# Per-head variances and the scaling of values on GpSimd instead of VectorE, in the node stage of a graph layer

### Which function is being tuned?

```
xn  = layernorm(x)                                   # 6250 x 256
k, v = xn @ Wk.T, xn @ Wv.T                          # 8 heads x 64, means taken out through the weights
k  = k * rsqrt(mean(k*k over a head) + eps)          # 16 variances a node: 8 of keys, 8 of values
v  = v * rsqrt(mean(v*v over a head) + eps)
dots[h] = k[h].T @ v[h]                              # summed over all nodes
h   = xn @ W                                         # the table for the graph attention
```

### What does the change do?

GpSimd gets its own program in the node stage. `variances` becomes five in-place halving additions over `sq` and one more into `var`, each waiting for the one before; the multiplication into `vs` follows for the tile before. VectorE keeps the reciprocal and the product of the two factors. `kstd` gets two buffers.

```diff
-        kstd = sb("kstd", [TP, 2 * MH])
+        kstd = sb("kstd", [TP, 2, 2 * MH])
...
             def invert(i):
                 v.wait_ge(kstd_ready, i + 1)
-                v.reciprocal(kvr[:, :], kstd[:, :]).then_inc(kvr_ready, 1)
-
-            def scale_values(i):
-                k = i % 2
+                if i >= 1:
+                    v.wait_ge(scl_ready, i)
+                v.reciprocal(kvr[:, :], kstd[:, i % 2, :]).then_inc(kvr_ready, 1)
+
+            def scale(i):
                 v.wait_ge(kvr_ready, i + 1)
+                if i >= 1:
+                    v.wait_ge(vs_ready, i)
                 v.tensor_tensor(scl[:, :], kvr[:, 0:MH], kvr[:, MH:2 * MH], ALU.mult).then_inc(scl_ready, 1)
-                v.wait_ge(scl_ready, i + 1)
-                if i >= 2:
-                    v.wait_ge(dt_done, i - 1)
-                v.tensor_tensor(vs[:, k, :].rearrange("p (h f) -> p h f", f=MF),
-                                vc[:, k, :].rearrange("p (h f) -> p h f", f=MF),
-                                bc(scl[:, :].unsqueeze(2), [TP, MH, MF]), ALU.mult).then_inc(vs_ready, 1)
...
-            def variances(i):
-                v.wait_ge(kv_copied, 4 * i + 4)
-                v.tensor_reduce(var[:, :], sq[:, i % 2, :].rearrange("p (h f) -> p h f", f=MF), axis=AX.X, op=ALU.add).then_inc(var_ready, 1)
...
                 if i >= 2:
-                    scale_values(i - 2)
+                    scale(i - 2)
...
-                if i >= 1:
-                    variances(i - 1)
...
+        @block.gpsimd
+        def _(pool):
+            def variances(i):
+                pool.wait_ge(kv_copied, 4 * i + 4)
+                if i >= 1:
+                    pool.wait_ge(kstd_ready, i)
+                q = sq[:, i % 2, :].rearrange("p (h f) -> p h f", f=MF)
+                for n, half in enumerate((32, 16, 8, 4, 2)):
+                    if n:
+                        pool.wait_ge(halved, 5 * i + n)
+                    pool.tensor_tensor(q[:, :, 0:half], q[:, :, 0:half], q[:, :, half:2 * half], ALU.add).then_inc(halved, 1)
+                pool.wait_ge(halved, 5 * i + 5)
+                pool.tensor_tensor(var[:, :], q[:, :, 0], q[:, :, 1], ALU.add).then_inc(var_ready, 1)
+
+            def values(i):
+                k = i % 2
+                pool.wait_ge(scl_ready, i + 1)
+                if i >= 2:
+                    pool.wait_ge(dt_done, i - 1)
+                pool.tensor_tensor(vs[:, k, :].rearrange("p (h f) -> p h f", f=MF),
+                                   vc[:, k, :].rearrange("p (h f) -> p h f", f=MF),
+                                   bc(scl[:, :].unsqueeze(2), [TP, MH, MF]), ALU.mult).then_inc(vs_ready, 1)
+
+            for i in range(NT):
+                variances(i)
+                if i >= 1:
+                    values(i - 1)
+            values(NT - 1)
...
             def heads(i):
                 act.wait_ge(var_ready, i + 1)
-                act.activation(kstd[:, :], var[:, :], ACT.Sqrt, bias=g.eps[0:TP, :], scale=1.0 / MF).then_inc(kstd_ready, 1)
+                if i >= 2:
+                    act.wait_ge(kvr_ready, i - 1)
+                act.activation(kstd[:, i % 2, :], var[:, :], ACT.Sqrt, bias=g.eps[0:TP, :], scale=1.0 / MF).then_inc(kstd_ready, 1)
```

More of the change, by code:

```diff
@@ L380, in node_loop @@
         kv_ready, kv_copied = sem("kv_ready"), sem("kv_copied")
+        halved = sem("halved")
         kvr_ready, scl_ready, vs_ready, dt_done = sem("kvr_ready"), sem("scl_ready"), sem("vs_ready"), sem("dt_done")
@@ L507, in _ @@
                 sort_step(SLOTS * i + 3)
-                if i >= 1:
-                    variances(i - 1)
[L510 to L514, removed]
+            invert(NT - 2)
+            scale(NT - 2)
+            invert(NT - 1)
+            scale(NT - 1)
+        @block.gpsimd
+        def _(pool):
+            def variances(i):
+                pool.wait_ge(kv_copied, 4 * i + 4)
+                if i >= 1:
+                    pool.wait_ge(kstd_ready, i)
[19 more added lines that the diff above has]
+            values(NT - 1)
         @block.tensor
```

### Where does the old version spend its time?

One profiled execution on the slowest core, in us unless ns is written; L12 is line 12 of the kernel. 1 busy time (PEld: TensorE's weight loads), 2 busy tenths in 40 slices (PEclk: granted clock), 3 DMA queues, 4 the chain that ended last, 5 costly groups with the idle time before them and its releaser, 6 DMA issues. The chain is left out here.

```text
span 2592.1 us, 39563 instructions
## 1 busy us (share of the span) xinstructions
PE 1762.3 (68%) x7294; PEld 1160.2 (45%) x7295; DVE 1581.1 (61%) x4382; ACT 983.2 (38%) x3423; POOL 1145.7 (44%) x1169
## 2 busy tenths in 40 slices
PE   5777868536778777777877776523344299999960
PEld 4444545324445444444544443323333166666640
DVE  5988878555666666666666665435555255555544
ACT  0344434325655656565556554301111022222210
POOL 0000000287777777777777774003434433333330
PEclk9899889856766776777677676766666599999985
DMA  2111111344445454544444456364443322222219
GB/s 62 50 49 43 49 37 49 101 133 124 136 128 143 123 140 122 143 130 134 130 135 139 125 143 64 110 197 133 131 127 102 114 64 61 65 63 64 65 53 383
DMA packets 171841, 282.64 MB, mean 109 GB/s; under 512 B 50615, under 2 KB 121908, under 8 KB 171431
## 3 DMA queue, kind: packets, MB, share of 16 engines
q0 software_dynamic: 63040, 147.33, 21.8%
q1 hardware_dynamic: 100807, 118.84, 14.8%
q10 hardware_dynamic: 7840, 14.79, 1.7%
HBM read 218.99 MB, written 61.76 MB: 108 GB/s over the span
## 5 line engine op out<-in xcount | busy, mean ns | idle before, releaser
L779 POOL DMA_INDIRECT all_store<-table_d,mix_colidx x832 | 842.4, 1012 | 749.5 <-DVE mix_colidx L787 496.3
L1037 PE MATMUL bank<-edge_spare 128*128 128x260 f32 x1664 | 682.3, 552 | 27.6 <-ACT edge_spare L1091 13.5
L1091 ACT ACTIVATE edge_spare<-all_store,edge_w 128x65 f32<-128x65 f32 x2496 | 620.8, 336 | 110.8 <-PE bank L1037 107.4
L937 DVE TENSOR_TENSOR acc_acc<-acc_acc,bank 128x260 f32 x832 | 350.3, 421 | 262.9 <-PE bank L1037 201.3
L1037 PEld LDWEIGHTS bank<-edge_spare 128*128 128x128 f32 x1664 | 401.1, 266 | 121.1 <-ACT edge_spare L1091 51.5
L1201 POOL DMA_INDIRECT xs_d<-token_xf,token_posi x100 | 126.1, 1261 | 316.4 <-issue 203.7
L1550 POOL DMA_INDIRECT ys_d<-expert_y,expert_goali x106 | 106.0, 1000 | 288.6 <-DVE expert_y L1664 284.1
L1000 PE MATMUL bank<-edge_hl,edge_spare 128*128 x832 | 116.1, 184 | 139.2 <-issue 133.9
L1578 PE MATMUL bank<-all_store,expert_xsT 128*128 x424 | 205.4, 607 | 1.1 <-ACT expert_xsT L1617 1.1
L1592 PE MATMUL bank<-all_store,expert_hT 128*128 x848 | 200.7, 379 | 0.6 <-DVE expert_hT L1649 0.6
L1000 PEld LDWEIGHTS bank<-edge_hl,edge_spare 128*128 128x128 bf16 x832 | 82.6, 99 | 250.6 <-issue 232.2
(11 more groups left out here) (266 smaller groups left out, 2461.8 us busy)
## 6 DMA issues: line engine op xcount, KB each, us to landing
expert_xs<-xs_d SPq DMA_DIRECT2D x106, 128.0 KB
all_store<-table_d,mix_colidx POOLq DMA_INDIRECT x832
mix_sort<-lrow_d SPq DMA_DIRECT2D x26, 512.0 KB, 4.4
edge_lbc<-lrow_d SPq DMA_DIRECT2D x26, 512.0 KB
all_store<-in_L_ffn_W ACTq DMA_DIRECT2D x16, 512.0 KB, 10.7
table_d<-node_tab SPq DMA_DIRECT2D x50, 128.9 KB
sums_d<-acc_acc SPq DMA_DIRECT2D x1, 6370.0 KB, 20.9
token_sums<-sums_d SPq DMA_DIRECT2D x10, 634.8 KB
```

The lines of the kernel that those rows point to most:

```text
L779: pool.indirect_dma_start(gat[:, c % RING, :], None, g.table_d, bass.IndirectOffsetOnAxis(ap=g.colidx[:, c:c + 1], axis=0)).then_inc(gathe ...
L937: v.tensor_tensor(a, a, AB[c % 4][:, 0:TW], ALU.add).then_inc(acc_done, 1)
L1037: pe.matmul(AB[c % 4][:, 0:TW], oh[:, (c // 4) % 2, c % 4, :], rhs[:, c % 6, :], start=True, stop=True).then_inc(agg_done, 1)
L1091: ins = act.activation(rhs[:, c % 6, h * HW:(h + 1) * HW], gat[:, c % RING, h * HW:(h + 1) * HW], ACT.Copy, scale=w[:, m % 2, j:j + 1])
```

### How long did it take before?

| what | value |
|---|---|
| median of 3 runs | 2594.45 us (2585.52 to 2596.25) |
| profiled execution, its time / its span | 2593.85 / 2592.1 us |
| span: PE, DVE, ACT, POOL busy | 1762.3, 1581.1, 983.2, 1145.7 us |
| 100 to 200 us: PE, DVE, ACT, POOL busy; granted clock | 75.73, 91.05, 42.34, 0.00 us; 0.92 |
| 200 to 300 us | 80.04, 78.29, 45.37, 0.00 us; 0.91 |
| 300 to 400 us | 73.60, 77.58, 40.41, 0.00 us; 0.88 |

### What happened to the run time?

Change in run time: +11.2%.

The changed kernel takes 2881.65 us (median of 4 runs, 2872.5 to 2884.17) where the kernel before takes 2589.98 us beside it: a ratio of 1.1123, 95% interval 1.1077 to 1.1168. It is 292 us slower.

A forecast was written before the change was run, and what follows sets the result against it. The prediction took VectorE to set the node stage's pace, at 8.1 us a tile. GpSimd and VectorE excluding each other made it 8.3 to 9.3: 0.7 us more times 50 is +35 us, 2630 us, range 2545 to 2700.

The forecast's parts named there:

- The direction: Whole kernel: slower was given chance 0.56, faster 0.30, within half a per cent 0.14.
- +35 us: Node stage: forecast loss, 0.7 us more a tile times 50 tiles, giving 2630 us.
- a chain of squares, sum, root, two copies and two squares: Node stage, each tile: 4.5 + 0.3 + 2.4 us plus handoffs, 7.5 us, leaving little gain.
- The engines keep each other out of SBUF: Node stage: likeliest case, GpSimd's two-input reads and the sort's two-input operations exclude each other; 8.3 to 9.3 us a tile.
- 8.1 us a tile: Node stage before the change: time of a tile of 125 nodes in the stretch 60 to 470 us.
- 3.9 us for the sort's steps and the product of the factors: Node stage: VectorE's remaining sort and scale work a tile, beside 1.4 us of single-input operations.
- The prices of GpSimd: Node stage, each tile: additions 2.0 us and scaling 0.7 at VectorE's rates; 4 and 1.4 at twice that, plus waits.
- The saving of 1.9 us a tile: Node stage: VectorE work removed from each of 50 tiles, 88 us; given back until TensorE limits, 1.2 to 1.5 us a tile.

### Why was the prediction wrong?

The main cause: GpSimd's program puts the sums of one tile ahead of the scaling of the tile before, and that closed a ring through four engines. Tile i's table, keys and values stand behind the product of tile i-2 on TensorE. That product waits for the scaling, the scaling stands behind the sums of tile i-1, those wait for the squares of tile i-1, and those squares need the keys and values of tile i-1. So one tile's scaling, product and multiplications could not run beside the next one's sums, and where the sort was already over 13.65 us passed from square to square, against 6.0 us before. Over the whole stage a tile took 14.7 us instead of 8.7. With GpSimd's scaling put ahead of its sums and nothing else changed the kernel took 2643 us instead of 2882: 238 of the 292 us came back.

- **The direction** (slower) was right, the size was not: +35 us was forecast, +292 us came, and 2882 lies outside 2545 to 2700.
- **The step that failed** was the ring. The prediction followed a chain of squares, sum, root, two copies and two squares, and made it 7.5 us a tile. It took the scaling as one more load for GpSimd, added to its time, and never asked what stands ahead of it in GpSimd's program and behind it in TensorE's. With sums 3.6 us, scaling 1.0, product, table, keys and values 7.9, and copy and square 1.1 us, as the trace of the changed kernel has them, the ring is 13.65 us. The diff alone shows its links: `variances(i)` ahead of `values(i - 1)`, and `product(i - 2)` ahead of `table(i)`. In the kernel before, the scaling stood on VectorE ahead of the next normalisation, and each reduction at the tail of its tile. So the product of tile i-2 had not to wait for anything that needs the squares of tile i-1.
- **A confirmation from the other side.** With GpSimd's order kept and TensorE's product moved behind keys and values, the kernel took 2680 us, and most turns took 9.65 us once the sort was over. With the scaling back on VectorE and only the sums on GpSimd it took 2662 us. The ring can be cut at each of these links.
- **"The engines keep each other out of SBUF"** was forecast as the cause. The mechanism is real: a sort operation of 0.68 us took 1.53 us when GpSimd's scaling had started just before it. But it is the smaller part: the same GpSimd work, put beside the kernel before with nobody waiting for it, cost 57 us (2643 against 2585 us). In the changed kernel the sort's operations grew by only 38 us, with VectorE's idle time around them. That the forecast's +35 us is of the size of those 57 is in part luck: its sum began at 8.1 us a tile where the stage before takes 436 / 50 = 8.7, and it put 3.9 us for the sort's steps and the product of the factors where its own rows give (209 + 7) / 50 = 4.3. With both set right it would have said about +25 us.
- **The prices of GpSimd** were about right. The six additions took 3.5 us undisturbed (4.1 in the mean of the changed kernel) where 4 was put down, the scaling 1.04 (1.10) where 1.4 was.
- **The saving of 1.9 us a tile** on VectorE was there and worth nothing. In the changed kernel VectorE waited 340 us before the reciprocal of the deviations, against 26 us before. Even with the order mended VectorE had no gain: the 95 us taken off it came back as 68 us in the sort, 26 us in the normalisation and some small ones, and its wait before that reciprocal grew by 59 us. That kernel's stage is 58 us longer than before. Sums that take GpSimd 3.5 us alone, and in the mean of that kernel 4.8 us with the waits between them, replaced a reduction of 1.21 us ahead of the root.
- **The clock** added to the ring but did not make it. In a turn of the changed kernel after the end of the sort TensorE had no matmul for about 5.6 us; then the product ran in 2.08 us and the table in 1.97, at a granted clock of 0.50 (1.2 GHz) in 732 to 736 us. In the kernel before, at 452 to 456 us and a granted clock of 1.00 (2.4 GHz), they took 1.06 and 1.16 us. Here are the windows of the changed kernel (us, busy us and count of PE, PEld, DVE, ACT, POOL, then the granted clock):

```profile
732.00:736.00 4.00, 3.98 (x13) 3.54 (x14) 0.00 (x0) 0.10 (x1) 0.00 (x0) 0.50 0.00 0
736.00:740.00 4.00, 4.00 (x10) 1.55 (x8) 1.28 (x6) 2.00 (x8) 0.00 (x0) 0.90 0.13 34
```

  That is some 2.4 us of the 13.65 (1.0 on the product, 0.8 on the table, 0.6 on the keys, 2.47 against 1.88 us). Without those 2.4 us the turn would still be about 11 us by this estimate, against 6.0 before. Over the stage TensorE was busy for 421 us at a mean granted clock of 0.74, against 334 us at 0.90 before: 87 us more, so at most some 87 of the 297 us came in by the lower clock. With the scaling put first, and TensorE's wait for it gone, it was 347 us at 0.86; a kernel with the full clock in the ring was not run.
- **What stays open:** how the last 58 us of the kernel with the scaling first split between longer VectorE operations and the later root. The rows give both, and no run separates them. They arise nearly all while the sort runs: once it is over, a tile of that kernel takes 6.3 us, against 6.0 before.

### What carries over to other kernels?

When an operation moves to another engine, write down that engine's whole program in order, and for each operation what stands ahead of it there and what stands behind its result elsewhere. A queue that works on two tiles can tie the older tile's output to the newer tile's input and close a ring, and its length is the sum of all its links, far above the moved work (here 13.65 us, of which the moved work is 4.6). Put the operation whose inputs are ready first; here swapping two lines was worth 238 us. And price what arithmetic on GpSimd takes from VectorE's two-input operations: here, in the good order, VectorE was relieved of 95 us and was then busy for 353 us where it had been busy for 344.

### What did the runs show of the hardware?

- GpSimd's arithmetic on 125 partitions of f32, undisturbed: 512 elements added in place 1.25 us, all six halving steps 3.5 us (3.6 from start to the end of the last), 512 elements times a broadcast factor 1.04 us. VectorE takes 0.69 us for the latter, so the ratio is 1.5; against the 0.68 us of a sort operation of 512 elements, on 128 partitions, the addition's is 1.8. The Trainium skill, "GPSIMD Engine Reference", section "3. Performance versus the Vector engine", has GpSimd 1.96 times as slow as VectorE for an addition of 2048 elements. The traces have it somewhat better at 512.
- VectorE's two-input operations and GpSimd's take turns. In the kernel with the scaling put first, a scaling that started at 305.30 us and ended at 306.78 held a sort operation that had been begun at 305.80 until 307.33. The Trainium skill, "SBUF — State Buffer", section "SBUF: two separate sides", describes the shared port pair as an exclusive lock held for a whole instruction. The trace agrees within its precision: the sort operation's 1.53 us are the 0.98 us that the scaling still ran and 0.55 us behind it, and such an operation takes 0.68 us alone.
- The normalisation, with one tensor input and two factors per partition, is held as well (0.41 us alone, 0.92 us in the mean with the scaling first, up to 1.34). The reduction (1211 ns in the mean beside GpSimd's idle work, 1214 before) and the moments (416 ns in the mean with the scaling first, 421 before) are not.
